# A decoder layer in one program: maxima on ScalarE's queue, high parts once in the stack images, weight pieces a step later, clears moved to cross-attention

## The chip, the cores and the metric

The kernel runs as one program on one core of a Trainium2 chip. The metric is the device time of one execution in microseconds, as the median over runs. Three runs of the kernel before gave 959.24 us in the median, from 952.53 to 969.18.

## The reference

The layer has a post-norm residual after each of three parts: self-attention, cross-attention on a context, and a mixture of experts with a shared expert. There are 16 batch elements of 256 tokens and 256 features; everything is float32.

```python
x = layernorm(x + self_attention(x))          # 16 heads of 16, rotary q and k, softmax
x = layernorm(x + cross_attention(x, ctx))    # one head of 256, softmax
x = layernorm(x + moe(x))                     # top 2 of 16 experts + shared expert
...
# self-attention, per batch element and head
q = q * cos + rotate_half(q) * sin;  k = k * cos + rotate_half(k) * sin
attn = softmax(einsum('qd,kd->qk', q, k) * hd ** -0.5);  out = attn @ v
```

## The kernel before, in words

There are three stages with a barrier between them: `self_attention`, `cross_attention` and `back_end` (routing, the expert rows, the shared expert). The change touches the first two.

**Self-attention** runs one batch element per step in a software pipeline of 18 steps and 2 before them; the steps are written out, not looped. In step i four elements are in work: element p = i + 2 gets its projections and rotary turn, l = i + 1 has its stacks loaded, s = i gets its scores by query with the maxima of their rows, and t = i - 1 gets its scores by key, exponentials and outputs; x = i - 2 has its outputs sent. Inside a step each engine runs through heads n = 0 to 15 and does other work at fixed n; each engine's order is fixed by the code, and semaphores tie them together.

Matmuls are made near float32-exact by splitting a factor into a high part (rounded) and a low part (the rest). For scores the product over 16 dimensions becomes one matmul over 48 rows: the query stack holds high, low, high and the key stack high, high, low. The way to the stacks goes through DRAM: after the transposes QT and KT (n = 13), ScalarE copies the high part (L582), VectorE subtracts the low part (L731), SP writes the three 16-row slots of q and of k into an image in DRAM (`parts_out`, L319, six DMAs of 256 KB), and in the next step, when those have landed, reads the image into two sides of `q_stack` and `k_stack` (L375, four DMAs of 48 rows of 8 KB, 384 KB each). They are wanted at n = 0 of the step after that.

The scores by key carry the negated maximum of each query as a 49th row of the query stack. VectorE's maxima (L754) of heads 0 to 7 are transposed at n = 9 (bank MT0), those of heads 8 to 15 at n = 1 of the next step (MT1). ScalarE copies them out (L594, `m_rows`), and SP moves them by two DMAs of 4 KB into the query stack (`maxima_in`, L313). TensorE waits for them (semaphores `m_in`) at n = 0 and n = 8 in `scores` (L444, L450). ScalarE's exponentials are L618; TensorE may be two heads ahead of them, and three heads ahead of the maxima.

SP's order in a step is: load xT for a later element, maxima MT1, the stack reads, the head stores of element x (L380), maxima MT0, the stack writes, one weight piece.

Eleven pieces of the weights of later stages are loaded into two buffers `s_raw`, one per step from step 2 on (L403); ScalarE takes the high part at n = 5 of the next step (L627), and GpSimd the low part at that step's end (L809).

ScalarE's queue carries one DMA per step, at the step's begin (L611): it clears 640 KB of `expert_rows` in DRAM, to which the back end later scatters the tokens of each expert.

**Cross-attention** is a pipeline of the same kind with a loop of two steps. Per step SP loads heads, x and context of a later element (L961, L963, L968) and stores results (L984, L987); VectorE's reciprocals (L1235) are the first to read the heads.

Of the kernel before, what the change touches and what calls it, by code (L numbers as in the profile page):

```python
# [10 lines left out]
P = 128  # L11
# [18 lines left out]
SLOTS = 3  # L30
ROWS = SLOTS * HD
# [141 lines left out]
def self_attention(nc, a, heads_dram, stacks_dram, ident, expert_rows, w_sgu, w_sdn, w_cross, low, bridge):  # L173
# [12 lines left out]
    with ExitStack() as ctx:  # L186
# [33 lines left out]
        no_rows = sb("no_rows", [D])  # L220
# [13 lines left out]
        rows_zero = sem("rows_zero")  # L234
        rows_cleared = sem("rows_cleared")
# [65 lines left out]
        def _(sp):  # L301
# [8 lines left out]
            def maxima_in(b, half):  # L310
                for c in range(2):
                    row = SIDE * c + ROWS
                    sp.dma_start(q_stack[b.n % STACKS][row:row + 1, QUART * half:QUART * (half + 1), :].bitcast(F32),  # L313
                                 m_rows[half][QUART * c:QUART * (c + 1), :].bitcast(F32)).then_inc(m_in[half], 16)

            def parts_out(b, kind, parts, order, done):
                for slot, part in enumerate(order):
                    image = stacks_dram[b.par, kind][:, HD * slot:HD * slot + HD, :].rearrange("c d (s t) -> (d s) c t", t=N)
                    sp.dma_start(image, parts[:, part].bitcast(F32)).then_inc(done[b.par], 16)  # L319
# [33 lines left out]
            def step(i):  # L353
# [9 lines left out]
                if t.inside():  # L363
                    sp.wait_ge(read[BANK["MT1"]], use(i, "MT1"))
                    maxima_in(t, 1)
                if l.inside():
# [4 lines left out]
                    sp.wait_ge(q_out[l.par], 16 * SLOTS * (l.n // 2 + 1))  # L371
                    sp.wait_ge(k_out[l.par], 16 * SLOTS * (l.n // 2 + 1))
                    for kind, stack in ((0, q_stack), (1, k_stack)):
                        for c in range(2):
                            sp.dma_start(stack[l.n % STACKS][SIDE * c:SIDE * c + ROWS].rearrange("r s t -> r (s t)").bitcast(F32),  # L375
                                         stacks_dram[l.par, kind, c]).then_inc(stack_in[l.n % STACKS], 16)
# [12 lines left out]
                if s.inside():  # L389
                    sp.wait_ge(read[BANK["MT0"]], use(i, "MT0"))  # L390
                    maxima_in(s, 0)
                if p.inside():
                    sp.wait_ge(read[BANK["QT"]], use(i, "QT"))
                    if p.n >= 2:
                        sp.wait_ge(stack_in[(p - 2).n % STACKS], 64 * ((p - 2).n // STACKS + 1))
                    parts_out(p, 0, q_hl, (0, 1, 0), q_out)
                    sp.wait_ge(read[BANK["KT"]], use(i, "KT"))
                    parts_out(p, 1, k_hl, (0, 0, 1), k_out)
# [7 lines left out]
            sp.wait_ge(rows_cleared, 16 * NB)  # L406

        @block.tensor
        def _(pe):
# [13 lines left out]
            def scores(s, t, n):  # L423
# [148 lines left out]
        def _(act):  # L572
# [22 lines left out]

            def x_hi_of(i, b):
# [6 lines left out]
            def step(i):  # L603
# [1645 lines left out]
```

## Time and profile before

| | |
|---|---|
| median of 3 runs | 959.24 us |
| profiled execution, time | 961.0 us |
| its span | 959.2 us |
| granted clock, mean over the span | 0.924 |
| TensorE busy | 823.9 us (86%) |
| VectorE busy | 630.3 us (66%) |
| ScalarE busy | 465.3 us (49%) |
| GpSimd busy | 404.7 us (42%) |
| DMA moved | 162.65 MB, mean 170 GB/s |

The span runs from the first to the last instruction; the time of an execution lies a little above it. Self-attention takes the span up to about 392 us, cross-attention up to about 600 us. Matmuls are pipelined and their ends are modelled, so a busy TensorE is not one at its peak. In waits, "A <- B" means that A stood idle until B was done.

### The profile page before, as it was taken

What the parts mean: (1) busy time and instruction counts of PE and PEld (TensorE: products, weight loads), DVE (VectorE), ACT (ScalarE), POOL (GpSimd) and SP (SyncE); (2) the same over time, 40 slices, a digit from 0 to 9 for tenths busy, and PEclk for the clock granted to TensorE, in tenths of its full rate; (3) what the DMA queues carried; (4) which work ended last, traced back from release to release, by engine and by line L of the source; (5) the groups of instructions that cost most, each with busy time, mean ns of one, the idle gap of its engine ahead of it and who ended that gap; (6) DMA issues with size and microseconds to landing.
All of it is one profiled execution on the core that took longest, in us unless ns stands there. A gap on an engine that the chain in (4) does not pass through costs nothing. (4 is left out here: it accounts for less than half of the span.)

```text
span 959.2 us, 19423 instructions
## 1 busy us (share of the span) xinstructions
PE 823.9 (86%) x6018; PEld 673.9 (70%) x6019; DVE 630.3 (66%) x1473; ACT 465.3 (49%) x1104; POOL 404.7 (42%) x424
## 2 busy tenths in 40 slices
PE   3489788988898978699999998799979999999993
PEld 2366555655566644488898886588769999988883
DVE  5357686776786754167776776666637777838886
ACT  1125466665565657255666554235425455523443
POOL 3442243343343300467777761077740000057773
PEclk9677899899898979799999999799989999999997
DMA  2758998999999892556666631257644555534642
GB/s 77 188 147 216 254 230 217 230 235 267 260 230 218 206 260 78 94 107 140 146 144 139 148 122 66 94 198 254 225 142 146 158 171 169 163 94 133 198 131 89
DMA packets 194516, 162.65 MB, mean 170 GB/s; under 512 B 82576, under 2 KB 179472, under 8 KB 191376
## 3 DMA queue, kind: packets, MB, share of 16 engines
q1 hardware_dynamic: 177808, 134.50, 54.6%
q0 software_dynamic: 6144, 16.79, 5.4%
q10 hardware_dynamic: 10496, 10.49, 3.2%
q8 instruction: 39, 0.64, 0.3%
q14 instruction: 29, 0.24, 0.1%
HBM read 81.91 MB, written 75.37 MB: 164 GB/s over the span
## 5 line engine op out<-in xcount | busy, mean ns | idle before, releaser
L754 DVE TENSOR_REDUCE neg_m<-ps_s 128x2 f32<-128x512 f32 x256 | 164.2, 686 | 66.2 <-PE ps_s L444 66.1
L618 ACT ACTIVATE probs<-ps_t 128x512 f32<-128x512 f32 x256 | 139.9, 600 | 67.9 <-PE ps_t L450 65.1
L444 PE MATMUL ps_s<-k_stack,q_stack 48*128 48x256 f32 x512 | 111.3, 336 | 48.9 <-DMA q_stack<-m_rows 24.2
L444 PEld LDWEIGHTS ps_s<-k_stack,q_stack 48*128 48x128 f32 x512 | 78.2, 208 | 101.4 <-issue 72.5
L111 PE MATMUL ps_f<-w_cross,w_sgu 128*128 128x512 f32 x552 | 133.6, 392 | 0.6 <-issue 0.6
L2142 POOL DMA_INDIRECT w_gu<-expert_outputs,pos x64 | 65.0, 1015 | 155.3 <-DMA expert_outputs<-low 136.8
L111 PEld LDWEIGHTS ps_f<-w_cross,w_sgu 128*128 128x128 f32 x552 | 100.9, 189 | 19.8 <-issue 0.7
L450 PE MATMUL ps_t<-q_stack,k_stack 49*128 49x256 f32 x512 | 112.2, 339 | 2.3 <-ACT probs L618 2.3
L111 PE MATMUL ps_g<-w_qkv,x_hl 128*128 128x512 f32 (+1 forms) x384 | 98.6, 411 | 16.8 <-DVE w_qkv L680 11.8
L793 POOL TENSOR_TENSOR w_dn<-w_dn 128x512 f32<-128x512 f32 x32 | 40.7, 1272 | 139.8 <-DVE w_dn L702 139.8
L111 PEld LDWEIGHTS ps_g<-w_qkv,x_hl 128*128 128x128 f32 x384 | 71.5, 230 | 30.5 <-DVE w_qkv L680 11.5
L1716 PEld LDWEIGHTS ps_f<-w_sdn,hid_hl 128*128 128x128 f32 x576 | 76.1, 194 | 15.3 <-DVE hid_hl L2000 5.1
L1716 PE MATMUL ps_f<-w_sdn,hid_hl 128*128 128x256 f32 x576 | 78.4, 287 | 8.6 <-DVE hid_hl L2000 7.1
L2131 POOL DMA_INDIRECT expert_rows<-x_all,pos x64 | 67.1, 1048 | 39.1 <-DVE pos L1933 19.9
L450 PEld LDWEIGHTS ps_t<-q_stack,k_stack 49*128 49x128 f32 x512 | 77.2, 206 | 5.7 <-ACT probs L618 4.1
L111 PE MATMUL ps_f<-w_gu,hid_hl 128*128 x474 | 77.9, 302 | 0.6 <-DVE hid_hl L2031 0.6
L466 PE MATMUL ps_o<-probs,low 128*32 128x256 f32 x1024 | 75.4, 416 | 0.6 <-ACT w_dn L588 0.6
L1810 ACT CAST hid_hl<-low 128x512 fp32r<-128x512 f32 x46 | 28.5, 620 | 74.9 <-DVE low L1996 74.9
L111 PEld LDWEIGHTS ps_f<-w_gu,hid_hl 128*128 128x128 f32 x474 | 63.3, 196 | 1.8 <-issue 1.5
L1996 DVE TENSOR_TENSOR low<-low,ps_f 128x512 f32<-128x512 f32 x46 | 31.6, 686 | 34.1 <-PE ps_f L111 34.1
L1804 ACT ACTIVATE low<-ps_f 128x512 f32<-128x512 f32 x46 | 27.4, 595 | 43.2 <-PE ps_f L111 43.2
L111 PE MATMUL ps_f<-w_dn,hid_hl 128*128 x237 | 48.1, 312 | 0.2 <-DVE hid_hl L2040 0.2
(209 smaller groups left out, 1648.5 us busy)
## 6 DMA issues: line engine op xcount, KB each, us to landing
stacks<-q_hl SPq DMA_DIRECT2D x48, 256.0 KB, 4.6
stacks<-k_hl SPq DMA_DIRECT2D x48, 256.0 KB, 4.6
q_stack<-stacks SPq DMA_DIRECT2D x32, 384.0 KB, 5.9
k_stack<-stacks SPq DMA_DIRECT2D x32, 384.0 KB, 9.3
expert_rows<-no_rows ACTq DMA_DIRECT2D x16, 640.0 KB, 4.7
low<-expert_rows SPq DMA_DIRECT2D x79, 128.0 KB, 2.1
expert_outputs<-low SPq DMA_DIRECT2D x79, 128.0 KB, 1.8
x2T_parts<-x_hl SPq DMA_DIRECT2D x32, 256.0 KB, 2.3
```

The costliest lines, as they stand in the source:

```text
L111: last = pe.matmul(out, lhs(l, c), rhs(r, c), start=(n == 0), stop=(n == len(todo) - 1))
L444: by_query = pe.matmul(ps_s[(H * s.n + n) % SCORES][:, k * N:(k + 1) * N], q[q_rows, slab, k * P:(k + 1) * P], kk[q_rows, slab, :], start= ...
L450: by_key = pe.matmul(ps_t[n % 2][:, k * N:(k + 1) * N], kk[k_rows, slab, k * P:(k + 1) * P], q[k_rows, slab, :], start=True, stop=True)
L466: last = pe.matmul(ps_o[32 * j:32 * j + 32, 0:N], v_aug[b.n % VS][:, k, HALF * side + slab, :], probs[:, slot % RING, k, :], start=(k == 0 ...
L618: act.activation(probs[:, n % RING], ps_t[n % 2].rearrange("p (t q) -> p t q", t=TT), ACT.Exp).then_inc(exp_done, 1)
L754: dve.tensor_reduce(neg_m[c][:, :, row], ps_s[(H * s.n + n) % SCORES].rearrange("p (t k) -> p t k", t=TT), AX.X, ALU.max, negate=True).the ...
L793: pool.tensor_tensor(t1[:, tile], t1[:, tile], t2[:, tile], ALU.add).then_inc(rope_b, 1)
L1716: last = pe.matmul(y_at(k.c // FC, q), hid_hl[k.c % 2][:, l, q * P:(q + 1) * P], w_sdn[:, r, f, :], start=(f == 0 and n == 0 and q % 2 == ...
L1810: act.copy(hid_hl[c % 2][:, 0], hid[c % 2][:]).then_inc(hid_hi, 1)
L1996: dve.tensor_tensor(hid[c % 2][:], hid[c % 2][:], ps_up[c % 2][:, :], ALU.mult).then_inc(hid_done, 1)
L2131: pool.indirect_dma_start(out=xs, out_offset=bass.IndirectOffsetOnAxis(ap=pos[:, k, t:t + 1], axis=0), in_=tile(t), in_offset=None).then_i ...
L2142: pool.indirect_dma_start(out=moved[t][:, k, :], out_offset=None, in_=ys, in_offset=bass.IndirectOffsetOnAxis(ap=pos[:, k, t:t + 1], axis= ...
```

## The change

Four edits are made together. (1) `maxima_in` moves from SP to ScalarE, one head after the copy it follows: at n = 2 and n = 10, with a wait for ScalarE's own copy. (2) The split of a weight piece, on ScalarE and GpSimd, comes one step later after its load. (3) The images in DRAM hold high and low part once (`PARTS` = 2): four writes in place of six, and each side of a stack is read by two DMAs, of 32 rows (both parts) and of 16 rows (the high part again), eight in place of four; the same bytes are read. (4) The clears of `expert_rows` and their source leave self-attention and ScalarE's queue; cross-attention's SP issues one per step, at the step's end.

```diff
@@ parts of a stack image
+PARTS = 2
...
-            def maxima_in(b, half):
-                for c in range(2):
-                    row = SIDE * c + ROWS
-                    sp.dma_start(q_stack[b.n % STACKS][row:row + 1, QUART * half:QUART * (half + 1), :].bitcast(F32),
-                                 m_rows[half][QUART * c:QUART * (c + 1), :].bitcast(F32)).then_inc(m_in[half], 16)
-
-            def parts_out(b, kind, parts, order, done):
-                for slot, part in enumerate(order):
-                    image = stacks_dram[b.par, kind][:, HD * slot:HD * slot + HD, :].rearrange("c d (s t) -> (d s) c t", t=N)
+            def parts_out(b, kind, parts, done):
+                for part in range(PARTS):
+                    image = stacks_dram[b.par, kind][:, HD * part:HD * part + HD, :].rearrange("c d (s t) -> (d s) c t", t=N)
                     sp.dma_start(image, parts[:, part].bitcast(F32)).then_inc(done[b.par], 16)
...
-                if t.inside():
-                    sp.wait_ge(read[BANK["MT1"]], use(i, "MT1"))
-                    maxima_in(t, 1)
...
-                    sp.wait_ge(q_out[l.par], 16 * SLOTS * (l.n // 2 + 1))
-                    sp.wait_ge(k_out[l.par], 16 * SLOTS * (l.n // 2 + 1))
-                    for kind, stack in ((0, q_stack), (1, k_stack)):
+                    sp.wait_ge(q_out[l.par], 16 * PARTS * (l.n // 2 + 1))
+                    sp.wait_ge(k_out[l.par], 16 * PARTS * (l.n // 2 + 1))
+                    for kind, stack, both, again in ((0, q_stack, 0, PARTS), (1, k_stack, 1, 0)):
                         for c in range(2):
-                            sp.dma_start(stack[l.n % STACKS][SIDE * c:SIDE * c + ROWS].rearrange("r s t -> r (s t)").bitcast(F32),
-                                         stacks_dram[l.par, kind, c]).then_inc(stack_in[l.n % STACKS], 16)
+                            for slot, parts in ((both, PARTS), (again, 1)):
+                                row = SIDE * c + HD * slot
+                                sp.dma_start(stack[l.n % STACKS][row:row + HD * parts].rearrange("r s t -> r (s t)").bitcast(F32),
+                                             stacks_dram[l.par, kind, c, 0:HD * parts]).then_inc(stack_in[l.n % STACKS], 16)
...
-                if s.inside():
-                    sp.wait_ge(read[BANK["MT0"]], use(i, "MT0"))
-                    maxima_in(s, 0)
...
-                    parts_out(p, 0, q_hl, (0, 1, 0), q_out)
+                    parts_out(p, 0, q_hl, q_out)
                     sp.wait_ge(read[BANK["KT"]], use(i, "KT"))
-                    parts_out(p, 1, k_hl, (0, 0, 1), k_out)
+                    parts_out(p, 1, k_hl, k_out)
...
-                        pe.wait_ge(stack_in[s.n % STACKS], 64 * (s.n // STACKS + 1))
+                        pe.wait_ge(stack_in[s.n % STACKS], 128 * (s.n // STACKS + 1))
...
+            def maxima_in(i, name, half, b):
+                act.wait_ge(read[BANK[name]], use(i, name))
+                for c in range(2):
+                    row = SIDE * c + ROWS
+                    act.dma_start(q_stack[b.n % STACKS][row:row + 1, QUART * half:QUART * (half + 1), :].bitcast(F32),
+                                  m_rows[half][QUART * c:QUART * (c + 1), :].bitcast(F32)).then_inc(m_in[half], 16)
...
-                if s.inside():
-
-                    if s.n == 0:
-                        act.wait_ge(rows_zero, 1)
-                    act.dma_start(expert_rows.rearrange("(k p) d -> p k d", p=P)[:, s.n * CLEAR:(s.n + 1) * CLEAR, :],
-                                  no_rows[:].unsqueeze(1).broadcast_to([P, CLEAR, D])).then_inc(rows_cleared, 16)
...
                     if n == 1 and t.inside():
                         maxima_out(i, "MT1", 1, t)
+                    if n == 2 and t.inside():
+                        maxima_in(i, "MT1", 1, t)
...
-                    if n == 5 and 0 <= i.n - S_FIRST - 1 < S_PIECES:
-                        j = i.n - S_FIRST - 1
+                    if n == 5 and 0 <= i.n - S_FIRST - 2 < S_PIECES:
+                        j = i.n - S_FIRST - 2
...
                     if n == 9 and s.inside():
                         maxima_out(i, "MT0", 0, s)
+                    if n == 10 and s.inside():
+                        maxima_in(i, "MT0", 0, s)
...
-                j = i.n - S_FIRST - 1
+                j = i.n - S_FIRST - 2
                 if 0 <= j < S_PIECES:
                     pool.wait_ge(s_hi, j + 1)
@@ cross-attention, at the end of SP's step
+                if i.inside():
+                    if i.static and i.n == 0:
+                        sp.wait_ge(rows_zero, 1)
+                    sp.dma_start(expert_rows.rearrange("(k p) d -> p k d", p=P)[:, bass.ds(i.n * CLEAR, CLEAR), :],
+                                 no_rows[:].unsqueeze(1).broadcast_to([P, CLEAR, D])).then_inc(rows_cleared, 16)
...
+            sp.wait_ge(rows_cleared, 16 * NB)
...
+            pool.memset(no_rows[:], 0.0).then_inc(rows_zero, 1)
             pipe.steps(pool, step)
...
-    stacks = dram("stacks", (2, 2, KC, SLOTS * HD, HALF * N))
+    stacks = dram("stacks", (2, 2, KC, PARTS * HD, HALF * N))
```

Three places in the orders of the engines show what moved. First SP's queue in one step of self-attention (`stacks` is the image in DRAM), before:

```order
L313 DMA q_stack<-m_rows 1x4x256 [waits read1]
L313 DMA q_stack<-m_rows 1x4x256
L375 DMA q_stack<-stacks 48x2048 [waits k_out0,q_out0,t_full]
L375 DMA q_stack<-stacks 48x2048
L375 DMA k_stack<-stacks 48x2048 x2
L380 DMA heads_out<-w_dn 64x4x256 [waits o_read]
L380 DMA heads_out<-w_dn 64x4x256
L313 DMA q_stack<-m_rows 1x4x256 [waits read1]
L313 DMA q_stack<-m_rows 1x4x256
L319 DMA stacks<-q_hl 128x2x256 [waits stack_in0,read0]
L319 DMA stacks<-q_hl 128x2x256 x2
```

and with the change:

```order
L366 DMA q_stack<-stacks 32x2048 [waits k_out0,q_out0,t_full]
L366 DMA q_stack<-stacks 16x2048
L366 DMA q_stack<-stacks 32x2048
L366 DMA q_stack<-stacks 16x2048
L366 DMA k_stack<-stacks 32x2048
L366 DMA k_stack<-stacks 16x2048
L366 DMA k_stack<-stacks 32x2048
L366 DMA k_stack<-stacks 16x2048
L371 DMA heads_out<-w_dn 64x4x256 [waits o_read]
L371 DMA heads_out<-w_dn 64x4x256
L311 DMA stacks<-q_hl 128x2x256 [waits stack_in0,read0]
L311 DMA stacks<-q_hl 128x2x256
```

The maxima and their waits are gone from this queue, the reads are twice as many, and each image has one write less.

Second, ScalarE from head 8 of a step on, before:

```order
L618 ACTIVATE probs<-ps_t 128x512 [waits t_full]
L594 CAST m_rows<-ps_g 8x256 [waits m_in0,full1]
L618 ACTIVATE probs<-ps_t 128x512 [waits t_full] x2
L588 COPY w_dn<-ps_o 128x256 [waits pv_done]
L601 CAST x_hl<-w_dn 128x512 [waits full0,xT_in0]
L618 ACTIVATE probs<-ps_t 128x512 [waits pv_done,t_full]
L618 ACTIVATE probs<-ps_t 128x512 [waits t_full]
L582 CAST q_hl<-ps_g 128x512 [waits full0,q_out0]
```

and with the change:

```order
L606 ACTIVATE probs<-ps_t 128x512 [waits t_full]
L581 CAST m_rows<-ps_g 8x256 [waits m_in0,full1]
L606 ACTIVATE probs<-ps_t 128x512 [waits t_full]
L587 DMA q_stack<-m_rows 1x4x256 [waits read1]
L587 DMA q_stack<-m_rows 1x4x256
L606 ACTIVATE probs<-ps_t 128x512 [waits t_full]
L575 COPY w_dn<-ps_o 128x256 [waits pv_done]
L595 CAST x_hl<-w_dn 128x512 [waits full0,xT_in0]
L606 ACTIVATE probs<-ps_t 128x512 [waits pv_done,t_full]
L606 ACTIVATE probs<-ps_t 128x512 [waits t_full]
L569 CAST q_hl<-ps_g 128x512 [waits full0,q_out0]
```

The two DMA issues stand between exponentials 10 and 11, ahead of the copies of the high parts of q and k.

Third, SP at the end of one step of cross-attention and the start of the next, with the change (before, the row of `no_rows` is not there):

```order
L981 DMA x2T_parts<-x_hl 128x2x256
L962 ISA [waits c_lo]
L962 DMA w_dn<-in_ctxT 128x2x256
L988 ISA
L988 DMA expert_rows<-no_rows 128x5x256
L955 ISA [waits xb_done,att_done]
L955 DMA w_dn<-heads_out 128x17x16
```

The clear comes ahead of the next heads on the same queue.

## Rows read from the trace of the kernel before

**Rows 1.** Timeline of ScalarE: start us, us, engine line op out<-in [idle before <-releaser].

```profile
86.74 0.36 ACT L594 CAST m_rows<-ps_g 8x256 fp32r<-8x256 f32 x1 [1.17 <-PE ps_g L475]
...
104.24 0.36 ACT L594 CAST m_rows<-ps_g 8x256 fp32r<-8x256 f32 x1 [0.99 <-PE ps_g L475]
...
331.79 0.36 ACT L594 CAST m_rows<-ps_g 8x256 fp32r<-8x256 f32 x1 [1.25 <-PE ps_g L475]
```

**Rows 2.** Stretch: us, busy of PE, PEld, DVE, ACT, POOL, PEclk, DMA share, GB/s.

```profile
82.00:331.80 249.80, 216.81 (x2018) 147.20 (x2018) 178.61 (x308) 150.87 (x317) 92.36 (x73) 0.92 0.92 232
```

**Rows 3.** Waits of TensorE (us, times, longest), and its timeline at three step starts.

```profile
PE ps_s L444 <- DMA q_stack<-m_rows: 24.2, 10, 5.0
...
196.66 0.35 PE L444 MATMUL ps_s<-k_stack,q_stack 48*128 48x256 f32 x1 [2.37 <-DMA q_stack<-m_rows]
...
237.11 0.35 PE L444 MATMUL ps_s<-k_stack,q_stack 48*128 48x256 f32 x1 [2.37 <-DMA q_stack<-m_rows]
...
339.77 0.35 PE L444 MATMUL ps_s<-k_stack,q_stack 48*128 48x256 f32 x1 [2.99 <-DMA q_stack<-m_rows]
```

**Rows 4.** Timeline of SP's issues; last, line L375 in 223 to 226 (issues, landing).

```profile
209.37 1.32 SPq L313 DMA_DIRECT2D q_stack<-m_rows  x2
214.10 1.77 SPq L319 DMA_DIRECT2D stacks<-q_hl  x3
...
223.76 0.80 SPq L375 DMA_DIRECT2D q_stack<-stacks  x2
...
L375 SPq DMA_DIRECT2D k_stack<-stacks x2: 424/752/1079, 224.6 to 225.7; - x2
...
DMA to landing us min/median/max: 4.8/7.5/9.3
```

**Rows 5.** DMA queue of ScalarE: packets, MB, share of 16 engines' span.

```profile
q10 hardware_dynamic: 10496, 10.49, 3.2%
```

**Rows 6.** Line L319 in 29 to 33: ns min/median/max, first and last start, landing.

```profile
L319 SPq DMA_DIRECT2D stacks<-q_hl x3: 381/472/490, 29.6 to 30.5; - x3
L319 SPq DMA_DIRECT2D stacks<-k_hl x3: 499/712/722, 31.0 to 32.3; - x3
...
DMA to landing us min/median/max: 2.2/2.9/3.5
```

**Rows 7.** Issues of lines L313 and L611, whole span, as in rows 6.

```profile
L313 SPq DMA_DIRECT2D q_stack<-m_rows x64: 572/605/799, 61.6 to 374.4; - x64
...
L611 ACTq DMA_DIRECT2D expert_rows<-no_rows x16: 378/378/445, 40.5 to 358.5; - x16
```

**Rows 8.** Timeline of ScalarE, and one row of TensorE, at a step's end.

```profile
208.98 0.36 ACT L594 CAST m_rows<-ps_g 8x256 fp32r<-8x256 f32 x1 [1.17 <-PE ps_g L475]
...
211.47 1.09 ACT L618 ACTIVATE probs<-ps_t 128x512 f32<-128x512 f32 x2
...
212.71 0.35 PE L444 MATMUL ps_s<-k_stack,q_stack 48*128 48x256 f32 x1
...
214.28 0.38 ACTq L611 DMA_DIRECT2D expert_rows<-no_rows  x1
214.35 0.43 ACT L588 COPY w_dn<-ps_o 128x256 f32<-128x256 f32 x1
```

**Rows 9.** The first clear (line L611 in 40 to 41), and TensorE's first scores.

```profile
L611 ACTq DMA_DIRECT2D expert_rows<-no_rows x1: 445/445/445, 40.5 to 40.5; - x1
...
DMA to landing us min/median/max: 7.2/7.2/7.2
...
46.29 0.80 PE L444 MATMUL ps_s<-k_stack,q_stack 48*128 48x256 f32 x4 [5.87 <-DMA k_stack<-stacks]
```

**Rows 10.** Heads in one step of cross-attention (L961, 463 to 465), and their first reader.

```profile
L961 SPq DMA_DIRECT2D w_dn<-heads_out x2: 395/994/1593, 463.4 to 464.0; - x2
...
DMA to landing us min/median/max: 3.2/3.7/4.1
...
472.00 0.35 DVE L1235 RECIPROCAL rec<-w_dn 128x32 f32<-128x32 f32 x1
```

More of the change, by code:

```diff
@@ L170, in heads_of, with self_attention @@
         return heads_dram.rearrange("(h d) (r w) -> h r d w", h=H, w=HD)
-def self_attention(nc, a, heads_dram, stacks_dram, ident, expert_rows, w_sgu, w_sdn, w_cross, low, bridge):
+def self_attention(nc, a, heads_dram, stacks_dram, ident, w_sgu, w_sdn, w_cross, low, bridge):
     pipe = Pipeline(-2, 2, 2, NB + 1, [("MT1", 1, -1), ("QK0", 0, 2), ("QK1", 1, 2), ("V", 0, 2), ("MT0", 1, 0),
@@ L219, in self_attention @@
         w_raw = in_space(4096, KC * 3 * D).rearrange("p (c n) -> p c n", c=KC)
-        no_rows = sb("no_rows", [D])
         s_raw = [sb(f"s_raw{p}", [512]) for p in range(2)]
@@ L233, in self_attention @@
         tables_in = sem("tables_in")
-        rows_zero = sem("rows_zero")
-        rows_cleared = sem("rows_cleared")
         weights_hi = sem("weights_hi")
@@ L394, in step @@
                     if p.n >= 2:
-                        sp.wait_ge(stack_in[(p - 2).n % STACKS], 64 * ((p - 2).n // STACKS + 1))
-                    parts_out(p, 0, q_hl, (0, 1, 0), q_out)
+                        sp.wait_ge(stack_in[(p - 2).n % STACKS], 128 * ((p - 2).n // STACKS + 1))
+                    parts_out(p, 0, q_hl, q_out)
                     sp.wait_ge(read[BANK["KT"]], use(i, "KT"))
-                    parts_out(p, 1, k_hl, (0, 0, 1), k_out)
+                    parts_out(p, 1, k_hl, k_out)
                 j = i.n - S_FIRST
@@ L405, in _ @@
             pipe.steps(sp, step)
-            sp.wait_ge(rows_cleared, 16 * NB)
         @block.tensor
@@ L637, in step @@
                         if p.n >= 1:
-                            act.wait_ge(q_out[(p - 1).par], 16 * SLOTS * ((p - 1).n // 2 + 1))
+                            act.wait_ge(q_out[(p - 1).par], 16 * PARTS * ((p - 1).n // 2 + 1))
                         hi_of(i, "QT", q_hl, q_hi)
                         if p.n >= 1:
-                            act.wait_ge(k_out[(p - 1).par], 16 * SLOTS * ((p - 1).n // 2 + 1))
+                            act.wait_ge(k_out[(p - 1).par], 16 * PARTS * ((p - 1).n // 2 + 1))
                         hi_of(i, "KT", k_hl, k_hi)
@@ L775, in _ @@
         def _(pool):
-            pool.memset(no_rows[:], 0.0).then_inc(rows_zero, 1)
             for p in range(STACKS):
@@ L847, in __init__, with cross_attention @@
         self.hid_lo = ctx.enter_context(nc.semaphore("hid_lo"))
-def cross_attention(nc, a, heads_dram, x2_all, x2T_hl, logits, ident, w_cross, places, shared, bridge):
+def cross_attention(nc, a, heads_dram, expert_rows, x2_all, x2T_hl, logits, ident, w_cross, places, shared, bridge):
     pipe = Pipeline(-1, 2, 14, NB + 1, [("XQ", 2, -1), ("PJ", 3, 0), ("AT", 1, 1), ("S2", 5, -1), ("X2T", 4, -2), ("XV", 7, -1),
@@ L937, in cross_attention @@
         routed = sem("c_routed")
+        rows_zero = sem("rows_zero")
+        rows_cleared = sem("rows_cleared")
+        no_rows = sb("no_rows", [D])
         heads_in_dram = bridge.heads_of(heads_dram)
@@ L2184, in layer @@
         bridge = Bridge(nc, ctx, w_dn.rearrange("p e r n -> p (e r n)"), w_cross)
-        self_attention(nc, a, heads, stacks, ident, xs, w_sgu, w_sdn, w_cross, low, bridge)
+        self_attention(nc, a, heads, stacks, ident, w_sgu, w_sdn, w_cross, low, bridge)
         logits = sb("logits", [TILES, NR])
@@ L2189, in layer @@
         shared = Hidden(nc, ctx, places.hid, w_sgu)
-        cross_attention(nc, a, heads, x2_all, x2T_hl, logits, ident, w_cross, places, shared, bridge)
+        cross_attention(nc, a, heads, xs, x2_all, x2T_hl, logits, ident, w_cross, places, shared, bridge)
         back_end(nc, a, logits, x2_all, x2T_hl, w_sgu, w_sdn, w_cross, w_dn, places, shared, xs, ys, out, ident)
```

## The prediction

> **What bounds the kernel now.** The whole change lies in self-attention and in its neighbour, cross-attention, so I read the pace of self-attention first. ScalarE's copy of the first maxima comes once a step, and its rows give the period: eleven steps run from 104.24 to 331.79 us, 20.69 us each, while the step before them, from 86.74 to 104.24, took 17.50 [rows 1]. That step does the same work apart from a weight piece and its wait, and nothing stalls in it. So some 3.2 us a step are not arithmetic. The second view, busy time by stretch, shows where they go: over these steps the DMA engines are busy 0.92 of the time and TensorE's granted clock is 0.92 too, so part of it runs at the lower of its two levels, 1.2 instead of 2.4 GHz [rows 2]. The third view, the waits, names the places: TensorE waits 24.2 us in ten places for the DMA that puts the maxima into the query stack, nearly always at the start of a step [rows 3]. In some steps it also waits in the middle, for exponentials that stand behind a weight piece which has not landed.
>
> The fourth view, the issues on SP's queue with their landings, tells why the maxima are late. At 209.37 SP issues them, a few us after the copy, but behind the four stack reads and two head stores already queued. One step further the last read lands at 225.7 + 9.3 = 235.0, the head stores behind it later still, and only then do the maxima let TensorE go, at 237.11, when it had been ready 2.37 us earlier; the reads alone would have kept it until 235.0 [rows 3, 4]. The reads in turn start at 223.76, when the last of six stack writes has landed, which were issued from 214.10 on [rows 4]. **This round trip through DRAM is the bound:** the writes begin 17.4 us into the step that starts at 196.66 (214.10 less 196.66), the chain to the maxima takes another 23.0 us (to 237.11), and together 40.45 us are two periods of 20.2.
>
> **The change, part by part.** *High parts once.* Two of six 256 KB writes go. Their price comes from ScalarE's queue, which carries nothing but the clears: 10.49 MB in 3.2% of the span are 30.7 us of all 16 engines, 1.92 us for each of 16 clears, and by bytes 0.77 us for a 256 KB write [rows 5]. That takes 1.53 us out of each chain. *Clears.* One clear per step is issued at the step's end, beside the first write (214.28 against 214.10) [rows 4, 8], and so lies among the writes: another 1.92 us out. Together 3.45 us less of DMA work per step. Busy share times period was 0.92 x 20.69 = 19.0 us; 15.6 us remain. The chain goes from 23.0 to 19.55 us, and (17.4 + 19.55) / 2 gives a period of at least 18.5. If the backlog into which the first write now runs also goes, the writes land by the 2.2 to 3.5 us after issue that the unloaded ones took [rows 6] (the last issued some 2.4 us after 214.10, so near 219 instead of 223.7): the chain loses 4.9 and the floor is 17.8.
>
> *Reads in eight.* The bytes of the stack reads stay the same, 1.5 MB; eight issues of about 0.42 us replace four [rows 4]. They queue faster than they land (the four land some 2.2 us apart), so issuing costs nothing while the queue is full. Each extra transfer could cost from nothing to the 2.2 us of a present one; I take nearly nothing, since the 256 KB writes at the start land 0.8 us apart ((32.3 + 3.5 - 29.6 - 2.2) / 5) however many are queued [rows 6]. SP's wait for the reads, raised from 64 to 128, is the same event.
>
> *Maxima on ScalarE's queue.* SP loses four issues and two waits per step that held up nothing. ScalarE gets four issues, between the 0.38 us of its clear and the 0.80 us of SP's longest, typically 0.61 [rows 7]: 4 x 0.61 less one clear, 2.1 us more in its stream. The pair after exponential 2 falls before idle time of ScalarE and I count it as hidden. The pair after exponential 10 falls where ScalarE works without a break from 208.98 to 214.8, and exponential 13 ends at 212.56, 0.15 us before TensorE's scores of head 15 at 212.71 [rows 8]. Of 1.22 us there some 0.4 run beside the exponential in flight (the clear's issue at 214.28 runs beside a copy at 214.35) and 0.15 is slack: 0.7 us on the path, bounds 0.2 and 1.6. So the compute side needs 17.5 + 0.7 = 18.2 per step. Do the maxima arrive sooner from the other queue? The clear issued at 40.54, with four reads in flight on SP's, landed 7.2 us later, at 47.7, after the last of those reads, for which TensorE had waited until 46.29 [rows 9]. It overtook nothing, and I keep the maxima last in the chain. The Trainium skill says both in one page (DMA: Bandwidth & Descriptors): under "Issuing engines are not separate DMA queues" that another engine saves only issue time, under "Queues, rings and completion order" that each engine takes turns between queues by packets. The row sides with the first. By the second the floor would be that of the reads alone, about one us per step lower, and the compute side would set the pace.
>
> *Pieces a step later.* ScalarE splits a piece a whole step later after its load, so those mid-step waits vanish; they are part of the 20.69. SP's wait for the lower part of piece j-2 now is for work of the same step, which GpSimd ends before SP has issued its writes; only the next piece and the next xT load queue behind it.
>
> *Cross-attention.* Each step gains a clear of 1.92 us on SP's queue, ahead of the next step's heads. Those land at 464.0 + 4.1 = 468.1 and are read at 472.00 [rows 10]: 3.9 us of slack against 1.92 and about 0.5 for the issue. Hidden; I charge 1 us in all for the first steps, up to 16 if that slack is used up elsewhere. GpSimd's moved memset has idle time at both ends.
>
> **Sum.** With both sides at 18.2 to 18.5 I take 18.3: 11 x 2.39 = 26.3 us. The step at 339.77 waits 2.99 us of the same kind, of which 2.5 go [rows 3]. At the start TensorE waits 5.87 us for the first reads [rows 9], which start two writes sooner: 1.5 us. Less 1 us: 29.3 us. The profiled execution (span 959.2, time 961.0) lies 1.8 us above the median of the runs, 959.24, so I take the gain off the median: **930 us.**
>
> **The rivals.** *Transfers still set the pace.* If the clears had only filled gaps between writes, the chain loses 1.53 us and not 3.45; the period is (17.4 + 21.5) / 2 = 19.45, the gain 11 x 1.24 + 1 + 1.5 - 1 = 15 us, time 944. For it: the maxima stay behind reads and head stores. Against: the share of 0.92 leaves few gaps. Chance 0.20. *ScalarE becomes the bound.* With all four issues at 0.80 us on the path the period is 17.5 + 3.2 = 20.7 and only about 3 us remain: 956. For it: the unbroken stretch. Against: it is busy 150.87 us in 249.80 [rows 2]. Chance 0.08.
>
> *Slower: the split reads cost whole transfers.* If a read of 16 or 32 rows holds the engines as long as one of 48, four more at 2.2 us are 8.7 us; DMA work per step is 15.6 + 8.7 = 24.3 us and the period no less, 3.6 us above today's: 959 + 11 x 3.6 and about 4 for the steps around, 1003. It decides from about 1.1 us per extra read, where (17.4 + 19.55 + 4.4) / 2 reaches 20.7. The Trainium skill has a rule for it (the same page, "Anatomy of one DMA"): about 2.0 us fixed per transfer plus bytes at 436 GB/s. By it, as an estimate, the four extra reads add 8 us. The trace disagrees where it can: 0.8 us per queued 256 KB write [rows 6], where that rule gives 2.6. Chance 0.06.
>
> *Everything hidden.* ScalarE's issues cost nothing and the floor is 17.8: 11 x 2.9 + 3 = 35, 924; with the clock at full speed throughout perhaps 17.0, which is 915. Chance 0.06 for less than 918.
>
> **How the numbers follow.** The forecast, 0.60, spans 18 to 19 us of period, 922 to 938. The range of 914 to 947 takes in the better case and the first rival and leaves out the other two. Differences under 2% (19 us) can't be told from no change here, since the three runs of before spread by 1.7%. Faster by over 2%, below 940: forecast and better case, with a little of the first rival, 0.68; within 2%: the first two rivals, 0.26; slower: 0.06.
>
> **What would show it.** Right: ScalarE's maxima copies 18.3 us apart, TensorE's waits for the maxima at step starts below 1 us, DMA share near 0.85, clock near 1, the stack reads starting 4 to 5 us after the first write's issue and not 9.7. The maxima's DMA on ScalarE's queue should still land only when head stores do. Wrong: reads landing more than 12 us after their first issue (split cost); gaps in ScalarE after exponential 10 with TensorE waiting for exponentials (issue cost); cross-attention steps that grow, with VectorE waiting for heads. If self-attention steps still stand at 20 us with a lower DMA share, the round trip was not the bound.

## The result, and the profile after

The changed kernel takes 934.54 us (median of 4 runs, 931.97 to 938.82) against 962.34 for the kernel before (4 runs): ratio 0.9718, 95% interval 0.9672 to 0.9764. The forecast was 930: a gain of 29.3 us, where 27.8 were measured. Medians here and below are over all runs, while the ratios of the experiments leave out slow runs, over 1.5% above the fastest of the same kernel. The two profiled executions have spans of 933.6 and 959.2 us, and the 25.6 us between them can be laid to places.

ScalarE's copies of the first maxima give the pace again. First, twelve steps in one row of busy time by stretch (us, busy of PE, PEld, DVE, ACT, POOL with instructions, granted clock, DMA share, GB/s), of the kernel before from 86.7:

```profile
86.70:331.80 245.10, 212.11 (x1971) 143.90 (x1972) 174.68 (x301) 148.32 (x312) 89.79 (x71) 0.92 0.92 233
```

and of the changed kernel, from the copy at 87.20 to that at 306.58:

```profile
87.20:306.60 219.40, 200.68 (x1970) 134.77 (x1972) 174.38 (x301) 148.15 (x311) 88.32 (x70) 0.99 0.82 195
```

The same matmuls now take 219.4 us instead of 245.1. Both columns of TensorE moved: it is busy 11.4 us less (212.1 to 200.7, at a granted clock of 0.99 instead of 0.92) and idle 14.3 us less (33.0 to 18.7). Over the eleven steps of [rows 1] the period is 18.32 us, (306.58 - 105.06) / 11, where it was 20.69: 26.1 us in all. The waits of TensorE in those steps (us, times, longest) are the answer to [rows 3]:

```profile
PE ps_s L431 <- ACT probs L606: 9.4, 24, 0.4
PE ps_s L431 <- DMA q_stack<-m_rows: 6.1, 6, 1.8
```

In the same twelve steps of the kernel before they were:

```profile
PE ps_s L444 <- DMA q_stack<-m_rows: 20.5, 8, 5.0
PE ps_s L444 <- ACT probs L618: 11.2, 7, 2.4
```

The waits for the maxima fell from 20.5 us in eight places (of the 24.2 in ten of [rows 3]) to 6.1 in six. The mid-step waits for an exponential behind a weight piece, 11.2 us in seven places, are gone, and a new one has come, 24 times 0.4 us for an exponential. The DMA chain, in the step that answers to [rows 4] (start us, us, issues of SP):

```profile
222.12 0.90 SPq L311 DMA_DIRECT2D stacks<-q_hl  x2
223.32 0.91 SPq L311 DMA_DIRECT2D stacks<-k_hl  x2
...
227.04 1.72 SPq L366 DMA_DIRECT2D q_stack<-stacks  x4
228.80 1.81 SPq L366 DMA_DIRECT2D k_stack<-stacks  x4
```

The reads start 4.9 us after the first write, not 9.7. Where the new wait comes from is seen on ScalarE and then on TensorE, at the place of [rows 8]:

```profile
234.65 0.60 ACT L606 ACTIVATE probs<-ps_t 128x512 f32<-128x512 f32 x1
234.66 1.20 ACTq L587 DMA_DIRECT2D q_stack<-m_rows  x2
235.90 0.60 ACT L606 ACTIVATE probs<-ps_t 128x512 f32<-128x512 f32 x1 [0.65 <-issue]
...
236.64 0.35 PE L431 MATMUL ps_s<-k_stack,q_stack 48*128 48x256 f32 x1 [0.38 <-ACT probs L606]
```

One issue of 0.6 us fits beside the exponential that is running; the second holds ScalarE for 0.65 us, and TensorE loses 0.4 of them. Cross-attention kept its step (two steps in 22.3 us in both kernels); its heads now land up to 5.4 us after their issue and are still read later ([rows 10] had 4.1):

```profile
L955 SPq DMA_DIRECT2D w_dn<-heads_out x2: 395/1631/2867, 450.9 to 451.5; - x2
...
DMA to landing us min/median/max: 4.5/5.0/5.4
...
L1235 DVE RECIPROCAL rec<-w_dn x1: 343/343/343, 459.2 to 459.2; 128x32 f32<-128x32 f32 x1
```

From the last maxima copy to the end the span is 585.7 us before and 585.9 with the change. So the clears that were moved into cross-attention show no cost there.

### The profile page after: what moved, and what is told of

It is laid out like the page before. It is cut to its first block and busy times, and to the rows that moved or that the text cites. A ratio compares the mean times of both kernels' runs of the same rounds, so it can differ in the third digit from the quotient of the medians.

```text
span 933.6 us, 19473 instructions
## 1 busy us (share of the span) xinstructions
PE 813.4 (87%) x6018; PEld 664.3 (71%) x6019; DVE 630.0 (67%) x1473; ACT 465.4 (50%) x1104; POOL 405.8 (43%) x424
## 5 line engine op out<-in xcount | busy, mean ns | idle before, releaser
L606 ACT ACTIVATE probs<-ps_t 128x512 f32<-128x512 f32 x256 | 144.2, 605 | 74.8 <-PE ps_t L437 51.9
L431 PE MATMUL ps_s<-k_stack,q_stack 48*128 48x256 f32 x512 | 110.4, 326 | 32.2 <-ACT probs L606 11.4
L431 PEld LDWEIGHTS ps_s<-k_stack,q_stack 48*128 48x128 f32 x512 | 75.2, 197 | 85.7 <-issue 58.0
L437 PE MATMUL ps_t<-q_stack,k_stack 49*128 49x256 f32 x512 | 114.5, 336 | 2.1 <-ACT probs L606 2.1
L112 PE MATMUL ps_g<-w_qkv,x_hl 128*128 128x512 f32 (+1 forms) x384 | 89.5, 382 | 16.9 <-DVE w_qkv L672 11.4
L112 PEld LDWEIGHTS ps_g<-w_qkv,x_hl 128*128 128x128 f32 x384 | 64.9, 209 | 29.3 <-DVE w_qkv L672 11.1
```

The source lines that it names most:

```text
L112: last = pe.matmul(out, lhs(l, c), rhs(r, c), start=(n == 0), stop=(n == len(todo) - 1))
L431: by_query = pe.matmul(ps_s[(H * s.n + n) % SCORES][:, k * N:(k + 1) * N], q[q_rows, slab, k * P:(k + 1) * P], kk[q_rows, slab, :], start= ...
L437: by_key = pe.matmul(ps_t[n % 2][:, k * N:(k + 1) * N], kk[k_rows, slab, k * P:(k + 1) * P], q[k_rows, slab, :], start=True, stop=True)
L606: act.activation(probs[:, n % RING], ps_t[n % 2].rearrange("p (t q) -> p t q", t=TT), ACT.Exp).then_inc(exp_done, 1)
```

## The experiments

Times are medians of 4 to 12 runs, for the kernel with 16 reads of 2; ratios are to the kernel before, run on the same chip in the same series.

| kernel | us | ratio (95%) | period, profile |
|---|---|---|---|
| changed | 934.5 | 0.9718 (0.9672 to 0.9764) | 18.32 |
| changed, three slots written, four reads | 951.1 | 0.9878 (0.9831 to 0.9925) | 19.65 |
| changed, clears back | 950.3 | 0.9879 (0.9833 to 0.9925) | 19.41 |
| changed, split one step after load | 935.8 | 0.9704 (0.9640 to 0.9768) | 18.24 |
| changed, maxima back on SP | 922.7 | 0.9605 (0.9558 to 0.9652) | 17.53 |
| the same, maxima ahead of head stores | 920.3 | 0.9539 (0.9507 to 0.9571) | 16.89 |
| changed, one DMA per half of maxima | 925.0 | 0.9604 (0.9554 to 0.9654) | 17.78 |
| changed, 12 reads | 957.5 | 0.9936 (0.9895 to 0.9976) | 20.25 |
| changed, 16 reads | 1009.6 | 1.0478 (1.0428 to 1.0529) | 23.58 |
| before, clears moved alone | 942.4 | 0.9796 (0.9751 to 0.9841) | 19.27 |
| before, high parts once alone | 949.5 | 0.9844 (0.9787 to 0.9902) | 19.58 |
| before, both of these | 930.5 | 0.9678 (0.9628 to 0.9728) | 17.77 |
| before, maxima on ScalarE alone | 966.8 | 1.0048 (1.0012 to 1.0084) | 20.56 |

The period is the mean of eleven steps of one profiled execution, taken as in [rows 1]. A second measure is the chain itself, worked out from the issues and landings on SP's queue: from a step's first stack write (or read) issued to its last landed, median of 16 steps.

| kernel | writes | reads |
|---|---|---|
| before | 9.40 | 11.50 |
| clears moved alone | 7.61 | 11.62 |
| high parts once alone | 8.11 | 11.73 |
| both | 5.07 | 11.61 |
| changed | 5.65 | 11.65 |
| changed, 12 reads of 16 rows | 5.60 | 13.98 |

### Four parts taken back, one at a time

```diff
-PARTS = 2
...
-                    parts_out(p, 0, q_hl, q_out)
+                    parts_out(p, 0, q_hl, (0, 1, 0), q_out)
```

> The changed kernel with three slots written and four reads of 48 rows again, all else as changed. Round-trip theory: two 256 KB writes of 0.77 us come back into the chain from the first stack write to the maxima; the changed kernel's chain (writes issued at 222.12, maxima in at 239.24, step start at 240.14) has about 0.9 us left, so the chain overshoots by some 0.6 us and the period rises by 0.3 to 0.8: 938 to 944 us, with waits of TensorE for the stack or the maxima at most step starts. Rival, the arithmetic side now sets the pace in full: 935 within 2 us. Rival, the split reads cost something: the four wide reads give time back and the kernel is at or below 932.

Measured 951, above what any of the three gave. The direction is the round trip's: the first steps alternate between 18 and 21 us. The size has a second source. In twelve steps at a clock of 0.99 the changed kernel needs 200.68 us for 1970 matmuls, 0.102 us each; here it is

```profile
86.90:303.00 216.10, 191.50 (x1820) 129.12 (x1824) 161.33 (x277) 136.88 (x286) 80.29 (x63) 0.95 0.86 211
```

0.105 each, at a granted clock of 0.95. The long steps also computed more slowly: of 1.33 us more per step some 0.5 are busy time (0.0033 us for each of 164 matmuls). The 21.17 us step from 104.82 has a clock of 0.92, the 17.96 us step behind it 1.00. But one of the eleven steps, 26.78 us from 256.95 at a clock of 0.77, holds 8.5 of the 14.6 us that they are longer together. What set it off is not known, and this execution (955.5 us) is the slowest of six, so the period of 19.65 is likely high.

```diff
+                if s.inside():
+                    act.dma_start(expert_rows.rearrange("(k p) d -> p k d", p=P)[:, s.n * CLEAR:(s.n + 1) * CLEAR, :],
+                                  no_rows[:].unsqueeze(1).broadcast_to([P, CLEAR, D])).then_inc(rows_cleared, 16)
```

> The changed kernel with the clears issued by ScalarE in self-attention again. Round-trip theory: 1.92 us of all 16 engines in each chain against 0.9 us of slack, so the period rises by 0.5 to 1.0 us in 12 steps, and ScalarE pays one more issue of 0.4: 940 to 947 us, DMA share of self-attention up from 0.83 to about 0.93, cross-attention as before. Rival, the clears fill gaps: 935 within 2 us.

950, a little above the range of the round-trip theory, for the same reason (clock 0.96; steps of some 21 us at 0.92 take turns with steps of 18 at 1.00); the DMA share rose to 0.87, not 0.93, since the steps grew. The clears do not fill gaps.

```diff
-                    if n == 2 and t.inside():
-                        maxima_in(i, "MT1", 1, t)
...
+                if s.inside():
+                    sp.wait_ge(read[BANK["MT0"]], use(i, "MT0"))
+                    maxima_in(s, 0)
```

> The changed kernel with the maxima issued by SP again. Two effects of opposite sign: ScalarE's two pairs of issues cost TensorE 0.4 us each per step (its waits for exponentials behind them), which come back, 0.8 us times 15 steps, 12 us; and the maxima stand behind the reads and head stores again, which land about 1 us after the maxima now do, at step starts that have no slack: up to 1 us a step. Theory that ScalarE's queue bought nothing: 925 to 933. Theory that the order of landing matters: 935 to 945.

922.7: ScalarE's queue bought nothing and cost 12 us. The step in which nothing is late shows it, by ScalarE's copies in this kernel:

```profile
84.64 0.36 ACT L593 CAST m_rows<-ps_g 8x256 fp32r<-8x256 f32 x1 [1.16 <-PE ps_g L474]
...
101.37 0.36 ACT L593 CAST m_rows<-ps_g 8x256 fp32r<-8x256 f32 x1 [1.18 <-PE ps_g L474]
```

16.73 us, where the changed kernel's shortest steps take 17.8: 1.1 us a step.

```diff
-                    if n == 5 and 0 <= i.n - S_FIRST - 2 < S_PIECES:
-                        j = i.n - S_FIRST - 2
+                    if n == 5 and 0 <= i.n - S_FIRST - 1 < S_PIECES:
+                        j = i.n - S_FIRST - 1
```

> The changed kernel with the weight pieces split one step after their load again. A piece now lands 4 us after its issue at the start of a step (203.66 to 207.46), some 3 us ahead of the exponential behind which ScalarE would read it, so on this theory nothing waits: 935 within 2 us. Rival, the mid-step waits come back (five of about 2 us in the kernel before): 942 to 947.

935.8: nothing waits for a piece. Splitting a piece later is worth nothing once the transfers are fewer. What it is worth alone in the kernel before, where pieces were waited for, was not tried.

### The maxima, two ways

```diff
-                for c in range(2):
-                    row = SIDE * c + ROWS
-                    act.dma_start(q_stack[b.n % STACKS][row:row + 1, QUART * half:QUART * (half + 1), :].bitcast(F32),
-                                  m_rows[half][QUART * c:QUART * (c + 1), :].bitcast(F32)).then_inc(m_in[half], 16)
+                act.dma_start(q_stack[b.n % STACKS][ROWS:P:SIDE, QUART * half:QUART * (half + 1), :].bitcast(F32),
+                              m_rows[half][0:HALF, :].bitcast(F32)).then_inc(m_in[half], 16)
```

> The changed kernel with the maxima still on ScalarE's queue, but one DMA for each half instead of two (rows 48 and 112 of the stack as one target). Theory that the second issue of a pair is what TensorE waits for: one issue of about 0.6 us fits under the exponential of 0.60 us that runs beside it, the gap of 0.65 us after it goes, the clean step falls from 17.84 to about 16.8 as with the maxima on SP, and the waits for the maxima at some step starts stay: 917 to 927 us. Rival, one DMA of twice the rows takes twice the issue: 935 within 2 us.

925, as the first theory has it. The issue now fits beside the exponential:

```profile
228.84 0.60 ACT L604 ACTIVATE probs<-ps_t 128x512 f32<-128x512 f32 x1
228.84 0.52 ACTq L585 DMA_DIRECT2D q_stack<-m_rows  x1
229.40 0.60 ACT L604 ACTIVATE probs<-ps_t 128x512 f32<-128x512 f32 x1
```

With the maxima on SP, only their place against the head stores is left:

```diff
+                if s.inside():
+                    sp.wait_ge(read[BANK["MT0"]], use(i, "MT0"))
+                    maxima_in(s, 0)
                 if x.inside() and x.n < NB - 1:
                     sp.wait_ge(o_read, GROUPS * x.n + GROUPS)
```

> The kernel with the maxima back on SP, and the first half's maxima issued ahead of the two head stores instead of behind them. In every second step TensorE there waited 1.2 to 2.2 us for maxima that stood behind a head store (landed 212.68, last stack read 210.48, TensorE ready at 209.99). Theory that the head stores are the last of the chain: those waits fall to 0.5 us or less, 5 to 8 steps times 1.5 us: 910 to 917 us. Rival, the landing of the reads or the clock sets those steps: 922 within 2 us.

The waits went as expected. TensorE's waits over twelve steps, with the maxima behind the head stores:

```profile
PE ps_s L443 <- DMA q_stack<-m_rows: 10.1, 6, 2.2
```

and ahead of them:

```profile
PE ps_s L443 <- DMA k_stack<-stacks: 2.1, 3, 1.1
...
PE ps_s L443 <- DMA q_stack<-m_rows: 0.8, 1, 0.8
```

The period fell to 16.89, which is the step in which nothing is late. The time fell less than that promises, 920 and not 910 to 917, and the intervals of the two kernels just touch. Part of the gain is given back behind it, as two stretches of the faster kernel show:

```profile
82.50:285.10 202.60, 196.77 (x1971) 132.31 (x1972) 173.48 (x301) 148.74 (x311) 88.60 (x70) 1.00 0.90 211
285.00:332.00 47.00, 40.11 (x348) 23.87 (x352) 26.15 (x41) 28.86 (x61) 1.68 (x2) 0.67 0.55 127
```

and the same last stretch of the slower one:

```profile
294.00:337.00 43.00, 33.21 (x340) 20.16 (x338) 26.10 (x41) 28.24 (x60) 1.85 (x2) 0.84 0.51 131
```

After twelve steps at full clock with hardly a gap, the end of self-attention in the faster kernel runs at a mean of 0.67 instead of 0.84 and takes 4 us longer. What makes the clock fall there was not tried.

### The price of a read that is cut

```diff
-                                row = SIDE * c + HD * slot
-                                sp.dma_start(stack[l.n % STACKS][row:row + HD * parts].rearrange("r s t -> r (s t)").bitcast(F32),
-                                             stacks_dram[l.par, kind, c, 0:HD * parts]).then_inc(stack_in[l.n % STACKS], 16)
+                                for h in range(2):
+                                    half = HD * parts // 2
+                                    row = SIDE * c + HD * slot + half * h
+                                    sp.dma_start(stack[l.n % STACKS][row:row + half].rearrange("r s t -> r (s t)").bitcast(F32),
+                                                 stacks_dram[l.par, kind, c, half * h:half * (h + 1)]).then_inc(stack_in[l.n % STACKS], 16)
```

> The changed kernel with every stack read cut in two again, sixteen reads per step, the bytes the same. Theory of the forecast, a queued read costs its bytes: the last read lands 11 to 13 us after the first is issued, as in the changed kernel (11.8), and the time is 935 to 940. Rival, a read holds the engines for as long as a whole one (about 1 us each): eight more are 8 us per step, the last lands some 20 us after the first issue, and the time is 975 or more. A third, issues of 0.42 us set it: sixteen are 6.7 us, less than the reads take, so no more than 940.

The rival's time came out, 1009.6, and its 20 us too: the reads are issued from 33.79, and TensorE's first scores follow 20.3 us later:

```profile
54.10 0.80 PE L433 MATMUL ps_s<-k_stack,q_stack 48*128 48x256 f32 x4 [14.32 <-DMA k_stack<-stacks]
```

But not by its mechanism. The packets of these first reads (8 KB each) are 16 at a time for 6.6 us and 8 at a time for 9.65 us; in the changed kernel 8 at a time never is a state of more than 0.3 us. A read of 8 rows is 8 packets and runs on 8 engines, and the other 8 stand still. The Trainium skill says this (DMA: Bandwidth & Descriptors, "Why a DMA increments its semaphore by 16 and not by 1", on how many engines a DMA gets): the largest number up to 16 that divides the slowest dimension of both sides, so 8 for 8 rows and 16 for 16, 32 and 48. The trace agrees. The next run asks whether that is all.

```diff
-                            for slot, parts in ((both, PARTS), (again, 1)):
+                            for slot, part in enumerate(((0, 1, 0), (0, 0, 1))[kind]):
...
+                                             stacks_dram[l.par, kind, c, HD * part:HD * (part + 1)]).then_inc(stack_in[l.n % STACKS], 16)
```

> The changed kernel with twelve stack reads of 16 rows each, the bytes the same, so four more transfers than the changed kernel and four fewer than the sixteen. Theory that the reads of 8 rows were dear because they ran on 8 of the 16 DMA engines (8 packets in flight for 9.65 us of the first reads of the sixteen, never so in the changed kernel): 16 rows fill all engines, the last read lands 11 to 13 us after the first issue, 935 to 940 us. Rival, each further transfer costs some 1 us whatever its rows: half of what the sixteen cost, 965 to 975.

957.5, between the two: neither theory holds. Sixteen engines were busy (16 packets at a time), and still the reads took 13.98 us:

```profile
L366 SPq DMA_DIRECT2D q_stack<-stacks x6: 338/420/421, 33.5 to 35.7; - x6
L366 SPq DMA_DIRECT2D k_stack<-stacks x6: 420/420/421, 36.2 to 38.5; - x6
...
DMA to landing us min/median/max: 3.0/6.2/9.0
```

The first lands 3.0 us after 33.5, the last 9.0 after 38.5, so they are (47.5 - 36.5) / 11 = 1.0 us apart: 128 KB in 1.0 us, where a read of 48 rows brings 384 KB in some 2.2 [rows 4]. So a narrow target is slow even with all engines at work. The Trainium skill offers a cause for it (SBUF — State Buffer, "Door 1: The DMA port swizzle"): bandwidth follows the number of the 16 ports that the partitions reach, four for 16 adjacent rows, eight for 32 or 48. The rates agree in part: a packet takes about 1.05 us both where 8 run and where 16 run, so 16 rows get twice the rate of 8, but the engines double there too; from 16 rows to 48, where the ports double, the rate rises only some 1.4 times. No run here changed the ports at equal rows, so the cause is not shown. In the changed kernel the read of 16 rows always follows one of 32, and the cut costs at most 0.1 to 0.2 us of 11.5 per step: kernels with four reads take 11.37 to 11.62 us for them, kernels with eight 11.49 to 11.73.

### Three parts done alone, and two together

```diff
-            def maxima_in(b, half):
-                for c in range(2):
-                    row = SIDE * c + ROWS
-                    sp.dma_start(q_stack[b.n % STACKS][row:row + 1, QUART * half:QUART * (half + 1), :].bitcast(F32),
...
+                    if n == 10 and s.inside():
+                        maxima_in(i, "MT0", 0, s)
```

> The kernel before with only the maxima moved to ScalarE's queue. TensorE still waits for the reads there, so ScalarE's 0.65 us after each pair fall into time that is waited for anyway. Theory that the maxima land ahead of the head stores: up to 2.1 us at a step start (reads 235.0, start 237.11), half of it per period, 948 to 955 us. Theory that the issue cost adds whatever the bound: 962 to 975. Theory that nothing changes while transfers set the pace: 957 to 965.

966.8, 0.5% more than before (0.1 to 0.8). The period hardly moved, and TensorE still waits 19.0 us in nine places for the maxima (20.5 in eight before): they land with the head stores on this queue too (below). New are 24 waits for exponentials, 11.8 us in all.

```diff
+PARTS = 2
...
-                    act.dma_start(expert_rows.rearrange("(k p) d -> p k d", p=P)[:, s.n * CLEAR:(s.n + 1) * CLEAR, :],
...
+                for part in range(PARTS):
```

> The kernel before with the two edits that take DMA work out of self-attention (each high part written once with eight reads, the clears in cross-attention) and neither of the other two: SP still issues the maxima, the pieces are split one step after their load. Theory that these two are the whole gain: 918 to 930 us, as with the maxima back on SP alone (922.7). Rival, the piece split sooner costs its mid-step waits once ScalarE's order is the old one: 932 to 940.

930.5. The interval overlaps that of the kernel with the later split (0.9605), and the two profiled spans are 925.5 and 925.4, so the later split is not shown to do anything here either. Its waits did not come back: in thirteen steps TensorE waits

```profile
PE ps_s L443 <- DMA q_stack<-m_rows: 12.2, 8, 2.5
PE ps_g L474 <- DVE k_hl L724: 0.6, 4, 0.2
PE ps_s L443 <- DVE neg_m L747: 0.6, 2, 0.4
```

and never for an exponential.

```diff
-                    act.dma_start(expert_rows.rearrange("(k p) d -> p k d", p=P)[:, s.n * CLEAR:(s.n + 1) * CLEAR, :],
-                                  no_rows[:].unsqueeze(1).broadcast_to([P, CLEAR, D])).then_inc(rows_cleared, 16)
...
+                    sp.dma_start(expert_rows.rearrange("(k p) d -> p k d", p=P)[:, bass.ds(i.n * CLEAR, CLEAR), :],
+                                 no_rows[:].unsqueeze(1).broadcast_to([P, CLEAR, D])).then_inc(rows_cleared, 16)
```

> The kernel before with only the clears moved to cross-attention. Theory of the chain over two steps: 1.92 us less in each, half of it per period, 0.96 x 11 to 12 steps and ScalarE's issue of 0.4: 947 to 952. Rival, the clears fill gaps between the writes: 958 to 964.

942.4, 18.6 us less than its kernel before (961.0) and more than expected. Besides the chain it took away the mid-step waits: those for an exponential are 1.0 us in three places of thirteen steps, against 11.2 in seven of twelve before. The waits for the maxima hardly fell, to 19.7 us in eight places of twelve steps from 20.5; that fits a TensorE that is held less in mid-step and so comes sooner to the step's start.

```profile
PE ps_s L440 <- DMA q_stack<-m_rows: 23.1, 9, 4.5
PE ps_s L440 <- ACT probs L608: 1.0, 3, 0.7
```

The last kernel has the two writes fewer and the reads in eight, and nothing else:

```diff
-                    parts_out(p, 0, q_hl, (0, 1, 0), q_out)
+                    parts_out(p, 0, q_hl, q_out)
```

> The kernel before with only the two writes taken out and the reads in eight. Theory of the chain over two steps: 1.53 us less in each, 0.77 to 1.33 per period: 945 to 953. Rival, the split reads cost something while the queue is full: 956 or more. With the clears moved alone, the two gains add up to that of both together if the chain stays the bound, and to more than it if the arithmetic side takes over.

949.5, 11.5 us less. The two gains, 18.6 and 11.5, are 30.1 together, and both edits at once gave 30.5. Both edits lie on one chain, and the sum fits that chain as the bound. That the throughput of the DMA engines alone set the pace would fit the sum too, but not the rest: their busy share fell from 0.92 to 0.88 and 0.87 with one edit and 0.85 with both, and with the maxima ahead of the head stores a share of 0.90 goes with a TensorE that is busy 97% of the time.

## Why the prediction was right, point by point

**The bound.** Right. Work that leaves the chain from the stack writes to the maxima shows in the time, additively, and the DMA's idle time does not hide it. Of the signs named beforehand the period, the DMA share (0.82), the clock and the start of the reads came; the waits for the maxima, up to 1.8 us, did not fall below 1.

**The chain's size.** The writes were to land 3.45 to 4.9 us sooner; in the kernel with both edits they do by 4.3 (9.40 to 5.07), with all four by 3.75. Half of that per period is 1.9 to 2.2; the period fell by 2.4 against 20.69. The rest fits two things that the forecast named and gave no price of their own. Busy time of the same matmuls fell by 11.4 us over twelve steps, with the granted clock, and the waits for exponentials by 11.2 - 9.4 = 1.8. Both lie in the 40 us of two periods as the writes do, so half of each counts: (3.75 + 0.95 + 0.15) / 2 = 2.4 per period. The same estimate from the traces gives 1.5 for the clears alone, 1.2 for the high parts once and 3.1 for both; 1.4, 1.1 and 2.9 were measured. With both edits and the maxima still on SP the period is 17.77, so the chain's floor was the 17.8 that the forecast gave for writes without a backlog, not the 18.5 that its sum of 18.3 leaned on.

**The arithmetic side, 17.5 + 0.7 = 18.2.** The sum came out near (the changed kernel's shortest steps take 17.8), but both terms were off. The step of [rows 1] that took 17.50 was not clean: in it TensorE waits 0.91 us for VectorE, in this row of the kernel before:

```profile
101.62 0.35 PE L444 MATMUL ps_s<-k_stack,q_stack 48*128 48x256 f32 x1 [0.91 <-DVE neg_m L754]
```

Clean is 16.73. And ScalarE's four issues cost 1.1, not 0.7: "the pair after exponential 2 falls before idle time of ScalarE and I count it as hidden" failed. Both pairs stop ScalarE for 0.65 us and TensorE for 0.4, and idle time later in the stream does not help a matmul that needs this exponential. The two errors cancelled, so that a period of 18.32 against 18.3 is in part luck: six of the eleven steps take the 17.8 of the arithmetic side, and waits for DMAs make up the rest.

**The maxima on ScalarE's queue.** Right: the move gains nothing, and the maxima "should still land only when head stores do". In 13 steps of the changed kernel the last update of the semaphore that TensorE waits for came between 0.17 us after and 1.32 us before the landing of the later head store, in the median 0.31 before it (issued 234.66, landed 239.89, head store 240.10). In the kernel before, on SP's own queue behind those stores, it was 0.35 after to 1.33 before, in the median 0.31 too. Issued ahead of the stores on SP's queue, they land 1.73 us before. Of the two statements of the Trainium skill that the forecast weighed (DMA: Bandwidth & Descriptors), the landings and the time agree with "Issuing engines are not separate DMA queues", that a second queue saves issue time alone; that each engine takes turns between queues by packets ("Queues, rings and completion order") brought no earlier landing here.

**Around the steps.** The start was to gain 1.5 us and gained none: TensorE's first scores stand at 46.38 instead of 46.29. The reads there begin 1.9 us sooner and take 2.0 longer (12.19 us against 10.21). Their number explains little of that: in three other kernels four first reads take 11.2 to 11.4 us, and eight take 10.9 to 12.3 in the others. Two writes fewer did bring the reads forward as forecast; why the first reads of the kernel before were that quick stays open. Cross-attention was to cost 1 us and shows no cost; 2.3 of 3.9 us of slack are left (landed 451.5 + 5.4, read at 459.2).

**The rivals.** That the clears only fill gaps is refuted (they alone are worth 18.6 us). ScalarE as the bound fell short, but was nearer than its chance of 0.08 says: without its issues the kernel is 12 us faster. Split reads are slow where all have 16 rows or fewer, not at the cut of this change: four more transfers cost 0.1 to 0.2 us a step at most, not 8.7. The 2.0 us per transfer that the forecast weighed from the Trainium skill (DMA: Bandwidth & Descriptors, "Anatomy of one DMA") is fitted there to DMAs that GpSimd issues, while the reads here are issued by SP.

## What to carry to other kernels

Where a transfer's round trip over several steps sets the pace, price an edit by the work it takes out of that chain, divide by the steps it spans, and look at the granted clock too: in two kernels here steps of 21 us ran at 0.92 and steps of 18 us at 1.00, which added to the gain. An issue on a busy engine's queue is free only as far as it fits beside the instruction in flight: one did here, the second of a pair did not. Before moving a small, late transfer to another queue, look at what stands ahead of it on its own: here the move left the maxima landing 1.1 us behind the last stack read (1.0 before, medians of 13 steps), putting them ahead of two stores brought them 0.2 us before it, and the kernel with that has the lowest median, 920.3 us.

## What was not expected of the hardware

A DMA onto few rows was slow twice over: 8 rows of 8 KB used 8 engines, and 16 rows used all 16 at 128 KB in 1.0 us, where 48 rows brought 384 KB in 2.2. And a stretch with TensorE busy 97% of the time at full clock (196.77 of 202.60 us) was followed by one at a mean of 0.67.
